# Two wide attention layers join the grouped one in one block; queries first in three banks; unused products beside the norms

## The chip, the cores and the metric

The program runs on the 8 cores of one Trainium2 chip. Core 2b + h works on batch b and on half h of its queries. The metric is the time of one execution in microseconds on the slowest core. The engines of a core run their own instruction streams and wait for one another by semaphores: TensorE (PE), VectorE (DVE), ScalarE (ACT), GpSimd (POOL) and SyncE (SP), which here only issues DMAs. Products land in the 8 banks of PSUM (2 KB per partition each); all else lies in SBUF.

## What is computed

Four layers stand behind one another, on x and ctx of shape (4, 256, 256). Cut to what matters, they are:

```python
x = layer0(x, ctx)      # grouped query attention: 32 heads of 8, out + x, layer norm
# layer 1, two "wide" cross attentions and an MLP:
for wq, bq, wk, bk, wv, bv, wo, bo, bias_k, bias_v, ln in two_sets:
    h = layer_norm(x, ln)
    q = (h @ wq + bq).reshape(b, 256, 16, 128)
    k = (ctx @ wk + bk).reshape(b, 256, 16, 128)
    v = (ctx @ wv + bv).reshape(b, 256, 16, 128)
    k, v = append(k, bias_k), append(v, bias_v)           # a learned 257th key and value
    weights = softmax(q @ k.T / sqrt(128))
    x = x + (weights @ v) @ wo + bo
x = x + gelu(layer_norm(x) @ w_fc1 + b_fc1) @ w_fc2 + b_fc2
x = layer2(x, ctx)      # one head of 256
x = layer3(ctx, x)      # 16 heads of 16 over ctx and x, rms norm, MLP
```

The output is (4, 256, 256) in fp32.

## The kernel before

Each core holds X, its batch's rows, as two tiles of 128 rows by 256 columns. In the wide layers it works on all 256 rows.

Every product of a wide layer is made from a high and a low part of each operand (fp32r, the low part being what the rounding left): high x high, high x low and low x high, which the table TERMS orders. A product over 256 channels is therefore 3 terms times 2 chunks, 6 matmuls of 128 by 256. Queries and keys of one head are 12 matmuls into one bank (`queries_and_keys`, L1509), the values of a pair of heads 12 into another (`values`, L1532), the two score tiles of a head 3 matmuls each (`score`, L1546), in a ring of three banks. Then `turn` transposes the weights (L1557), `context` multiplies with the values (L1569) and `output` projects a pair of heads (L1580) and adds to psO, a bank that keeps its sum over all 16 heads. That bank is started by a product of a row of ones with the output bias, 1 by 512 (L1593).

For each head, ScalarE makes the high part of queries and keys (L1622), the two exponentials (L1635), the high parts of the turned weights and of the context (L1643, L1649); VectorE makes the low part of queries and keys (`low_qk`, L1674), adds the value row to psV and so frees it (`take_v`, L1683), finds the row maxima (L1691), divides by the sums (L1696, L1701) and makes the low parts (L1706, L1712). GpSimd makes the low parts of the weights (L1353, L1336) and values (L1458), and issues one of the two loads of each pair's weights (L1344); SyncE issues the other. Weights of pair g lie in a ring of three, and pairs are numbered 0 to 15 over both layers.

The order of each engine's instructions is written out by hand, as loops over i, 0 to 17: in step i TensorE does score(i), the projections of head i + 2, the transposes of head i - 1, the context of head i - 2, and on some steps the values of a pair and an output. There is no scheduler.

Each stage (the grouped attention of layer 0, each wide layer, the MLP, and so on) is a block of its own. At its end all engines meet at a barrier (rows that read "UNCONDITIONAL_BRANCH" in the order, PEq in the rows of idle time). A stage also takes and gives back its own PSUM banks.

A wide layer starts with the norm of class `Norm`: statistics on VectorE (L112 to L123), the square root on ScalarE (L154) and, behind it, the load of the exponential's table (L155), the normed tiles on VectorE (L130), four transposes (L145), hT with scale and offset on ScalarE (L158), its high and low part on VectorE (L136, L137). TensorE has, beside this, the keys of head 0, the bias product and part of the first pair's values. The layer ends with the addition of psO to X on VectorE (L1733). GQA's last step on VectorE writes X (L1123).

## Time and profile before

| what | us |
| --- | --- |
| median of 3 runs | 334.83 |
| lowest and highest | 334.45, 335.06 |
| the profiled execution, its own time | 335.16 |
| its span on the slowest core (core 0) | 333.4 |
| spans of cores 0 to 7 | 333.4, 331.4, 331.4, 330.1, 331.2, 332.8, 331.5, 332.3 |
| granted TensorE clock of the cores, mean of the span | 0.963 to 0.969 |

The span runs from the first to the last instruction of the core; the execution's own time has 1.8 us more, which lies around it. The profile gives for each engine how long it was busy, and for groups of instructions on one line how long they took (us, or ns for one) and what ended the idle time before them. A granted clock of 1.00 is TensorE's full clock of 2.4 GHz, 0.50 is 1.2 GHz. Times within the span are counted from its start.

### The profile page before, as it was taken

How to read it: one execution, taken by the hardware profiler on the slowest of the kernel's cores; microseconds unless marked ns; L12 is line 12 of the kernel's file. 1: busy time of each engine (PE TensorE's matmuls, PEld its weight loads, DVE VectorE, ACT ScalarE, POOL GpSimd, SP SyncE). 2: the span in 40 equal slices, each digit the busy share in tenths (PEclk: the TensorE clock that was granted, in tenths of full speed). 3: DMA queues.
4: the chain of work that ended last, by engine and by line, in shares of the span. 5: the costliest groups of instructions: out<-in, count | busy, mean ns of one | idle time of the engine just before them, and what ended most of it. 6: DMA issues, size and time to landing. Idle time of an engine off the chain costs nothing. (4 is left out here: it accounts for less than half of the span.)

```text
span 333.4 us, 6610 instructions; the slowest of 8 cores (330.1 to 333.4 us)
## 1 busy us (share of the span) xinstructions
PE 292.1 (88%) x2304; PEld 258.3 (77%) x2304; DVE 211.4 (63%) x576; ACT 197.7 (59%) x532; POOL 152.6 (46%) x204
## 2 busy tenths in 40 slices
PE   5899998689899999987889999999879796988766
PEld 5677776458899999985879999999768674765455
DVE  0489998546788877864378877878540143878320
ACT  8589998244766766665256766666443251687342
POOL 7355952327657788782169577663600202000000
PEclk9979999969999999999599999999999999999969
DMA  4799345052547655563055566991300001500000
GB/s 136 175 337 332 128 147 205 0 161 94 201 147 222 208 188 161 204 220 128 1 188 144 196 205 174 262 328 70 129 1 2 0 0 39 214 0 2 0 3 16
DMA packets 10514, 44.75 MB, mean 134 GB/s; under 512 B 1137, under 2 KB 2161, under 8 KB 9202
## 3 DMA queue, kind: packets, MB, share of 16 engines
q1 hardware_dynamic: 7890, 30.17, 27.5%
q0 software_dynamic: 2448, 13.63, 12.9%
q10 hardware_dynamic: 144, 0.52, 0.6%
q8 instruction: 19, 0.31, 0.4%
q14 instruction: 13, 0.11, 0.1%
HBM read 44.19 MB, written 0.13 MB: 133 GB/s over the span
## 5 line engine op out<-in xcount | busy, mean ns | idle before, releaser
L1635 ACT ACTIVATE wide_psS<-wide_psS,wide_nmax 128x257 f32<-128x257 f32 x64 | 28.4, 444 | 44.8 <-DVE wide_nmax L1691 44.8
L1353 POOL TENSOR_TENSOR wide_qkv<-wide_qkv_full,wide_qkv 128x768 fp32r<-128x768 f32 x22 | 40.1, 1844 | 2.0 <-DMA wide_qkv<-in_qkv 1.8
L1458 POOL TENSOR_TENSOR wide_v<-wide_v_full,wide_v 128x512 fp32r<-128x512 f32 x16 | 20.6, 1288 | 27.4 <-ACT wide_v L1629 27.4
L939 ACT ACTIVATE gqa_Sm<-gqa_Sm,gqa_nmax 128x256 f32<-128x256 f32 x64 | 31.9, 502 | 2.0 <-DVE gqa_nmax L1054 1.7
L1674 DVE SCALAR_TENSOR_TENSOR wide_qk<-wide_psQ,first_a,wide_qk 128x512 fp32r<-128x512 f32 x32 | 23.9, 746 | 11.1 <-ACT wide_qk L1622 11.1
L1569 PE MATMUL wide_psC<-wide_PT,wide_v 128*128 128x256 f32 x192 | 30.4, 294 | 0.0
L1546 PE MATMUL wide_psS<-wide_qk 128*128 128x258 f32 x192 | 29.4, 286 | 0.5 <-DVE wide_Pr L1701 0.5
L1622 ACT ACTIVATE wide_qk<-wide_psQ,first_a 128x512 fp32r<-128x512 f32 x32 | 22.0, 689 | 12.0 <-PE wide_psQ L1509 11.7
L1701 DVE TENSOR_SCALAR wide_Pr<-wide_psS,wide_rec 128x256 f32<-128x256 f32 x64 | 28.0, 480 | 1.1
L1580 PE MATMUL wide_psO<-wide_wo,wide_ctxT 128*128 128x256 f32 x192 | 25.9, 282 | 0.8 <-DVE wide_ctxT L1712 0.8
L1546 PEld LDWEIGHTS wide_psS<-wide_qk 128*128 128x128 f32 x192 | 25.7, 191 | 1.1 <-DVE wide_Pr L1701 0.9
L1691 DVE TENSOR_REDUCE wide_nmax<-wide_psS 128x1 f32<-128x257 f32 x64 | 24.2, 418 | 1.4 <-PE wide_psS L1546 1.4
L1580 PEld LDWEIGHTS wide_psO<-wide_wo,wide_ctxT 128*128 128x128 f32 x192 | 24.0, 189 | 1.2 <-DVE wide_ctxT L1712 1.2
L1569 PEld LDWEIGHTS wide_psC<-wide_PT,wide_v 128*128 128x128 f32 x192 | 24.8, 189 | 0.0
L1509 PE MATMUL wide_psQ<-cT_high,wide_qkv 128*128 128x256 f32 x88 | 18.7, 294 | 6.9 <-PEq L759 3.2
L1336 POOL TENSOR_TENSOR wide_wo<-wide_wo_full,wide_wo 128x512 fp32r<-128x512 f32 x16 | 20.6, 1287 | 8.8 <-ACT wide_wo L1332 8.7
L829 PE MATMUL gqa_psT<-consts,gqa_Sm 128*128 128x128 f32 x128 | 21.2, 290 | 3.1 <-ACT gqa_Sm L939 2.6
L1054 DVE CUSTOM_DVE_ANT_0 gqa_Sm<-gqa_psS,mask 128x256 f32<-128x256 f32 x64 | 23.7, 415 | 0.0
L1706 DVE TENSOR_TENSOR wide_PT<-wide_psT,wide_PT 128x512 fp32r<-128x512 f32 x32 | 21.8, 682 | 2.1 <-ACT wide_PT L1643 2.1
L1557 PE MATMUL wide_psT<-consts,wide_Pr 128*128 128x128 f32 x128 | 19.3, 274 | 2.4 <-DVE wide_PT L1706 2.4
L1696 DVE RECIPROCAL wide_rec<-wide_sums 128x2 f32<-128x2 f32 x32 | 5.3, 166 | 24.1 <-ACT wide_psS L1635 24.1
L1509 PEld LDWEIGHTS wide_psQ<-cT_high,wide_qkv 128*128 128x128 f32 x88 | 13.6, 191 | 9.0 <-issue 4.2
(254 smaller groups left out, 760.3 us busy)
## 6 DMA issues: line engine op xcount, KB each, us to landing
wide_qkv_full<-in_qkv SPq DMA_DIRECT2D x16, 768.0 KB, 4.5
wide_qkv<-in_qkv POOLq DMA_DIRECT2D x11, 768.0 KB, 5.0
wide_wo_full<-in_wo SPq DMA_DIRECT2D x16, 256.0 KB, 3.8
wide_qkv_last<-in_qkv POOLq DMA_DIRECT2D x5, 768.0 KB, 4.7
value_rows<-in_bv SPq DMA_DIRECT2D x2, 1024.0 KB, 11.1
learned_value_rows<-in_bias_v SPq DMA_DIRECT2D x2, 1024.0 KB, 14.8
mlp_w<-in_w_fc SPq DMA_DIRECT2D x2, 1024.0 KB, 12.7
mlp_w<-in_mlp_w SPq DMA_DIRECT2D x2, 1024.0 KB, 7.7
```

The source lines that it names most:

```text
L939: nc.scalar.activation(Sm[:, m % SM, at], Sm[:, m % SM, at], ACT.Exp, bias=nmax[:, m % SM, x:x + 1], scale=-1.0, accum_out=sums[:, m // (2 ...
L1054: nc.vector.tensor_tensor_reduce(Sm[:, m % SM, at], psS[:, m % RING, at], mask[:, qt, :], -1.0, 3.4e38, ALU.add, ALU.min, nmax[:, m % SM, ...
L1353: pool.tensor_tensor(self.qkv[g % self.QKV_RING][:, 1, piece], self.qkv_full[:, g % 2, piece], self.qkv[g % self.QKV_RING][:, 0, piece].bi ...
L1509: ins = nc.tensor.matmul(psQ[:, kind * S:(kind + 1) * S], w.qkv[g % w.QKV_RING][:, x, o:o + P], src[y][:, c, :], start=(x, y, c) == (0, 0, 0),
L1546: ins = nc.tensor.matmul(psS[:, n % RING, 0:KW], qk[:, h % QK, x, qt * P:(qt + 1) * P], qk[:, h % QK, y, S:S + KW], start=(x, y) == (0, 0) ...
L1569: ins = nc.tensor.matmul(psC[:, 0:S], v[:, h // 2 % 2, x, st, o:o + P], PT[:, h % 2, y, st, :], start=(x, y, st) == (0, 0, 0), stop=(x, y, ...
L1580: ins = nc.tensor.matmul(psO[:, t * D:(t + 1) * D], ctxT[:, (2 * p + c) % CTX, x, t * P:(t + 1) * P], w.wo[:, g % w.WO_RING, y, c * D:(c + ...
L1622: nc.scalar.activation(qk[:, h % QK, 0, 0:2 * S], psQ[:, :], ACT.Identity, bias=bq[:, h:h + 1]).then_inc(s.qk_hi, 1)
L1635: nc.scalar.activation(psS[:, n % RING, 0:KS], psS[:, n % RING, 0:KS], ACT.Exp, bias=nmax[:, n % 4:n % 4 + 1], accum_out=sums[:, h % 2, qt ...
L1674: nc.vector.scalar_tensor_tensor(out=qk[:, h % QK, 1, 0:2 * S], in0=psQ[:, :], scalar=bq[:, h:h + 1], in1=qk[:, h % QK, 0, 0:2 * S].bitcas ...
L1691: nc.vector.tensor_reduce(nmax[:, n % 4:n % 4 + 1], psS[:, n % RING, 0:KS], AXX, ALU.max, negate=True).then_inc(s.maxed, 1)
L1701: nc.vector.tensor_scalar(Pr[:, h % 2, qt, :], psS[:, (2 * h + qt) % RING, 0:S], rec[:, h % 2, qt:qt + 1], None, ALU.mult).then_inc(s.norm ...
```

## The change

The grouped attention no longer runs a block of its own but hands back its engines' programs (`Programs`), and one class, `WideHeads`, has the programs of both wide layers, numbered through: heads 0 to 31, pairs 0 to 15. All run in one block, so there is no barrier between the three stages. PSUM is one tile of 8 banks for all of them, and what was the grouped layer's padded queries in SBUF is one tile `shared`, whose space the wide layers use for queries, keys, values and turned weights. SyncE waits for the grouped layer's `finished` semaphore, and GpSimd for `scored` and `finished`. GpSimd makes the learned key's parts of both layers at the beginning.

At the start of a wide layer:

- The queries of its first three heads are made behind one another, each into a bank of its own (psO, psC and psQ). All high-part terms of hT come first (12 matmuls, once `high_ready` is signalled), then those with its low part (6). Keys of the first three heads are made apart: in the first layer before the norm (heads 0 and 1 into psQ, head 2 into psT), together with values(0); for the second layer at the end of the first one.
- `fill` makes 12 products ahead of the norm's transposes and 6 behind them. They go into a score bank that the scores write later, and nothing reads them.
- ScalarE makes the high part of hT directly from the transposes; VectorE makes the full hT from them too (`low_parts`), and then the low part.
- The bias product stands at the head of the first `output`, at i = 4.
- On VectorE, the first take of values stands at i = 1, behind the maximum and the norm of head 0. Before, it stood ahead of the loop. In the first layer, the values of pair 1 are made at i = 0, as before.

At the end of the first wide layer TensorE makes keys 16 and 17 (i = 14), values 8 (i = 15), keys 18 (i = 17) and, behind the last output, values 9 for the second one. All other numbers (rings of 3 for scores and weights, the loads beside the layers) are as before.

```diff
-        if self.parts is not None:
-            for c in range(KC):
-                dve.wait_ge(self.hT_ready, c + 1)
-                link(nc.vector.tensor_copy(self.parts[0][:, c, :], self.hT[:, c, :]))
-                nc.vector.tensor_tensor(self.parts[1][:, c, :], self.hT[:, c, :], self.parts[0][:, c, :].bitcast(F32),
-                                        ALU.subtract).then_inc(self.parts_ready, 1)
+    def low_parts(self, dve):
+        for c in reversed(range(KC)):
+            dve.wait_ge(self.transposed, KC)
+            if c == 0:
+                dve.wait_ge(self.high_ready, 1)
+            self.nc.vector.tensor_scalar(self.hT[:, c, :], self.ps[:, c, 0:self.nt * P], self.scale[:, c:c + 1],
+                                         self.offset[:, c:c + 1], ALU.mult, ALU.add).then_inc(self.hT_ready, 1)
+        for c in reversed(range(KC)):
+            dve.wait_ge(self.hT_ready, KC - c)
+            dve.wait_ge(self.high_ready, c + 1)
+            self.nc.vector.tensor_tensor(self.parts[1][:, c, :], self.hT[:, c, :], self.parts[0][:, c, :].bitcast(F32),
+                                         ALU.subtract).then_inc(self.parts_ready, 1)
...
+        if self.parts is not None:
+            for c in range(KC):
+                act.wait_ge(self.transposed, c + 1)
+                if c == 1:
+                    act.wait_ge(self.hT_ready, 1)
+                scaled(self.parts[0][:, c, :], c).then_inc(self.high_ready, 1)
+            return
...
-            pe.wait_ge(w.qkv_split, 2 * (p0 + 1))
-            keys(0)
-            pe.wait_ge(bo_in, 32)
-            nc.tensor.matmul(psO[:, :], ones, bo_row.unsqueeze(1).broadcast_to([1, NT, D]), start=True, stop=False)
-            normed.tensor(pe)
-            values(0, range(NT // 2))
-            queries(0)
-            values(0, range(NT // 2, NT))
-            queries_and_keys(1)
-            for i in range(H + 2):
-                if i < H:
-                    score(i)
-                for p in values_at(i)[:i == 0]:
-                    values(p)
+LOW_LAST = [(0, 0), (1, 0), (0, 1)]
...
+    FILL = (12, 6)
...
+    def place(self, kind, h):
+        i = h % self.H
+        if kind == "k":
+            return self.psT[:, 0:S] if i == 2 else self.psQ[:, i * S:(i + 1) * S]
+        return (self.psO, self.psC, self.psQ)[i][:, 0:S]
+    def together(self, h):
+        return {0: (h, h + 1), 2: (h,)}[h % self.H]
+    def values_at(self, layer, i):
+        if i == 0:
+            return [1] if layer == 0 else []
+        if layer == 0 and i == self.H - 1:
+            return [self.PAIRS]
+        return [self.PAIRS * layer + (i + 1) // 2] if i % 2 == 1 and 3 <= i < self.H - 1 else []
+    def keys_at(self, layer, i):
+        h = {self.H - 2: self.H, self.H + 1: self.H + 2}.get(i)
+        return [h] if layer == 0 and h else []
...
+        def queries(h0):
+            heads = range(h0, h0 + QK)
+            pe.wait_ge(s.qk_lo, self.job("k", h0))
+            if h0:
+                pe.wait_ge(s.ctx_ready, h0)
+                pe.wait_ge(s.x_added, 1)
+            pe.wait_ge(self.normed[h0 // H].high_ready, KC)
+            for h in heads:
+                project(h, 0, self.place("q", h), h_parts, LOW_LAST[0:2])
+            pe.wait_ge(self.normed[h0 // H].parts_ready, KC)
+            for h in heads:
+                project(h, 0, self.place("q", h), h_parts, LOW_LAST[2:]).then_inc(s.qk_done, 1)
+        def fill(n):
+            for i in range(n):
+                nc.tensor.matmul(psS[:, 2, 0:S], c_parts[0][:, 0, 0:P], c_parts[0][:, 0, 0:S], start=True, stop=True)
...
+        def output(g):
+            if g % PAIRS == 0:
+                layer = g // PAIRS
+                pe.wait_ge(self.bo_in, 32)
+                nc.tensor.matmul(psO, self.ones, self.bo[:, layer * D:(layer + 1) * D].unsqueeze(1)
+                                 .broadcast_to([1, NT, D]), start=True, stop=False)
+            pe.wait_ge(w.wo_split, g + 1)
...
+        pe.wait_ge(self.context_parts.ready, 1)
+        keys(0)
+        values(0)
+        keys(2)
+        for layer in range(2):
+            h0 = H * layer
+            fill(self.FILL[0])
+            self.normed[layer].tensor(pe)
+            fill(self.FILL[1])
+            queries(h0)
+            for i in range(H + 2):
+                if i < H:
+                    score(h0 + i)
+                if i == 0:
+                    for g in self.values_at(layer, i):
+                        values(g)
+                if 3 <= i + 2 < H:
+                    queries_and_keys(h0 + i + 2)
+                if 1 <= i <= H:
+                    turn(h0 + i - 1)
+                for h in self.keys_at(layer, i):
+                    keys(h)
+                if i >= 2:
+                    context(h0 + i - 2)
+                if i > 0:
+                    for g in self.values_at(layer, i):
+                        values(g)
+                for p in self.output_at(i):
+                    output(PAIRS * layer + p)
+            if layer == 0:
+                values(PAIRS + 1)
...
+        high("k", 0)
+        high("k", 2)
+        for layer in range(2):
+            h0 = H * layer
+            self.normed[layer].scalar(act)
+            high("q", h0)
+            high("q", h0 + 1)
+            for i in range(H + 2):
+                if i == 1:
+                    high("q", h0 + 2)
+                    high_v(0 if layer == 0 else PAIRS + 1)
...
+        for layer in range(2):
+            h0 = H * layer
+            self.normed[layer].vector(dve)
+            self.normed[layer].low_parts(dve)
+            if layer == 0:
+                low("k", 0)
+                low("k", 2)
+            low("q", h0)
+            low("q", h0 + 1)
+            for i in range(H + 2):
+                if i == 1:
+                    low("q", h0 + 2)
+                    take_v(0 if layer == 0 else PAIRS + 1)
+                for g in self.values_at(layer, i - 1):
+                    take_v(g)
+                if i < H:
+                    top(h0 + i)
+                    norm(h0 + i)
+                if 3 <= i + 2 < H:
+                    low_qk(h0 + i + 2)
+                if 1 <= i <= H:
+                    low_turned(h0 + i - 1)
+                for h in self.keys_at(layer, i):
+                    low("k", h)
...
+            @block.tensor
+            def _(pe):
+                grouped.tensor(pe)
+                wide.tensor(pe)
```

TensorE at the start of the first wide layer. `cT_high` and `cT_low` are the parts of the context, `wide_hT_high` those of the normed rows, `banks` any PSUM bank, `shared` here the low part of hT or, with 258 columns, queries and keys; L1620 are the unused products. Before:

```order
L1593 MATMUL wide_psO<-wide_bo,consts 128x512 [waits later_rows_in]
L145 MATMUL wide_psS<-consts,wide_norm_xn 128x128 [waits wide1_norm_tile_normed] x2
...
L1532 MATMUL wide_psV<-wide_qkv,cT_high 128x256 [waits wide_qkv_split]
...
L1509 MATMUL wide_psQ<-wide_hT_high,wide_qkv 128x256 [waits wide1_norm_parts_ready]
...
L1509 MATMUL wide_psQ<-cT_high,wide_qkv 128x256 [waits wide_qk_lo]
...
L1546 MATMUL wide_psS<-wide_qk 128x258 [waits wide_extra_key,wide_qk_lo]
L1546 MATMUL wide_psS<-wide_qk 128x258 x5
L1532 MATMUL wide_psV<-wide_qkv,cT_high 128x256 [waits wide_v_taken,wide_qkv_split]
```

And now:

```order
L1620 MATMUL banks<-cT_high 128x256 x12
L162 MATMUL banks<-consts,wide_norm_xn 128x128 [waits wide0_norm_tile_normed] x2
L162 MATMUL banks<-consts,wide_norm_xn 128x128 x2
L1620 MATMUL banks<-cT_high 128x256 x6
L1586 MATMUL banks<-wide_hT_high,wide_qkv 128x256 [waits wide0_norm_high_ready,wide_qk_lo]
L1586 MATMUL banks<-wide_hT_high,wide_qkv 128x256 x11
L1586 MATMUL banks<-shared,wide_qkv 128x256 [waits wide0_norm_parts_ready]
L1586 MATMUL banks<-shared,wide_qkv 128x256 x5
L1649 MATMUL banks<-shared 128x258 [waits wide_extra_key,wide_qk_lo]
L1649 MATMUL banks<-shared 128x258 x5
L1636 MATMUL banks<-wide_qkv,cT_high 128x256 [waits wide_v_taken,wide_qkv_split]
```

The bias product and the values are gone from between the transposes and the queries; the queries wait for `wide_qk_lo`, and values(1) still stand right behind the first score, waiting for `wide_v_taken`.

VectorE in the same place. `wide_nmax` is the row maximum (negated), `wide_Pr` the scaled weights, `wide_v_full` the taken values; L1674 and L1810 are low parts of queries and keys. Before:

```order
L136 CAST wide_hT_high<-wide_hT 128x256 [waits wide1_norm_hT_ready]
L137 TENSOR_TENSOR wide_hT_low<-wide_hT,wide_hT_high 128x256 [waits wide1_norm_small]
...
L1674 SCALAR_TENSOR_TENSOR wide_qk<-wide_psQ,first_a,wide_qk 128x512 [waits wide_qk_hi]
L1683 TENSOR_TENSOR wide_v_full<-wide_psV,value_rows 128x512 [waits wide_v_done]
L1674 SCALAR_TENSOR_TENSOR wide_qk<-wide_psQ,first_a,wide_qk 128x512 [waits wide_qk_hi]
L1691 TENSOR_REDUCE wide_nmax<-wide_psS 128x1 [waits wide_scored] x2
```

And now:

```order
L149 TENSOR_SCALAR wide_hT<-banks,first_a 128x256 [waits wide0_norm_transposed]
L149 TENSOR_SCALAR wide_hT<-banks,first_a 128x256 [waits wide0_norm_high_ready,wide0_norm_transposed]
L154 TENSOR_TENSOR shared<-wide_hT,wide_hT_high 128x256 [waits wide0_norm_high_ready,wide0_norm_hT_ready] x2
L1810 SCALAR_TENSOR_TENSOR shared<-banks,first_a,shared 128x256 [waits wide_qk_hi]
L1810 SCALAR_TENSOR_TENSOR shared<-banks,first_a,shared 128x256
L1810 SCALAR_TENSOR_TENSOR shared<-banks,first_a,shared 128x256 [waits wide_qk_hi] x3
L1836 TENSOR_REDUCE wide_nmax<-banks 128x1 [waits wide_scored] x2
...
L1846 TENSOR_SCALAR wide_Pr<-banks,wide_rec 128x256 [waits wide_rec_ready]
...
L1810 SCALAR_TENSOR_TENSOR shared<-banks,first_a,shared 128x256 [waits wide_qk_hi]
L1829 TENSOR_TENSOR wide_v_full<-banks,value_rows 128x512 [waits value_rows_ready,wide_v_done]
L1829 TENSOR_TENSOR wide_v_full<-banks,value_rows 128x512 [waits wide_v_done]
```

The take of the first values has moved from ahead of the first maximum to behind head 0's scaled weights and the third head's low part; the low parts of keys 0 and 1 stand behind those of hT.

TensorE at the end of the first wide layer, before:

```order
L1569 MATMUL wide_psC<-wide_PT,wide_v 128x256 x5
L1580 MATMUL wide_psO<-wide_wo,wide_ctxT 128x256 [waits wide_ctx_ready,wide_wo_split]
L1580 MATMUL wide_psO<-wide_wo,wide_ctxT 128x256 x5
L1580 MATMUL wide_psO<-wide_wo,wide_ctxT 128x256 [waits wide_ctx_ready]
L1580 MATMUL wide_psO<-wide_wo,wide_ctxT 128x256 x5
L1428 UNCONDITIONAL_BRANCH
L1493 UNCONDITIONAL_BRANCH [waits barrier_Pool_Activation_PE_DVE_SP_release]
L1509 MATMUL wide_psQ<-cT_high,wide_qkv_last 128x256 [waits wide_qkv_split]
```

And now:

```order
L1586 MATMUL banks<-cT_high,wide_qkv 128x256 [waits wide_pt_lo,wide_qkv_split]
...
L1672 MATMUL banks<-shared 128x256 x5
...
L1689 MATMUL banks<-wide_wo,wide_ctxT 128x256 [waits wide_ctx_ready]
L1689 MATMUL banks<-wide_wo,wide_ctxT 128x256 x5
L1636 MATMUL banks<-wide_qkv,cT_high 128x256 [waits wide_v_taken,wide_qkv_split]
...
L1620 MATMUL banks<-cT_high 128x256 x12
L162 MATMUL banks<-consts,wide_norm_xn 128x128 [waits wide1_norm_tile_normed] x2
```

Keys of head 18 (L1586) now stand ahead of the last context and output, values(9) (L1636) and the unused products behind them, and the barrier is gone.

## Rows read from the trace of the kernel before

**Rows 1.** The page's first line: the span of the slowest core.

```profile
span 333.4 us, 6610 instructions; the slowest of 8 cores (330.1 to 333.4 us)
```

**Rows 2.** Windows of core 0: us; busy us (and instructions) by engine; PEclk, DMA, GB/s.

```profile
core 0: us, PE busy (x) PEld busy (x) DVE busy (x) ACT busy (x) POOL busy (x), PEclk, DMA share, GB/s
62.80:66.00 3.20, 0.03 (x1) 0.06 (x1) 2.76 (x10) 0.75 (x4) 0.22 (x7) 1.00 0.00 0
69.00:73.00 4.00, 3.60 (x16) 3.19 (x16) 1.35 (x4) 1.02 (x2) 0.00 (x0) 0.50 0.64 204
100.00:110.00 10.00, 10.00 (x85) 9.84 (x85) 7.66 (x19) 6.58 (x19) 8.15 (x10) 1.00 0.66 195
159.20:165.00 5.80, 5.49 (x24) 5.19 (x25) 1.35 (x2) 1.30 (x2) 0.00 (x0) 0.50 0.00 1
```

**Rows 3.** Timeline, core 0, first wide start: start, us, engine, line [idle before <-releaser].

```profile
64.64 0.88 DVE L1123 SCALAR_TENSOR_TENSOR X<-gqa_centred,gqa_rstd,first_rows 128x256 f32<-128x256 f32 x2
65.82 0.75 DVE L112 BATCH_NORM_STATS2 wide_norm_stats<-X 128x6 f32<-128x256 f32 x2 [0.30 <-PEq L759]
67.12 2.07 PE L1593 MATMUL wide_psO<-wide_bo,consts 1*128 1x512 f32 x2
67.34 1.28 ACT L155 ACT_TABLE_LOAD   x1
67.56 0.74 DVE L130 TENSOR_SCALAR wide_norm_xn<-X,wide_norm_mv,wide_norm_rstd 128x256 f32<-128x256 f32 x2
69.84 1.02 ACT L158 ACTIVATE wide_hT<-wide_psS,first_a 128x256 f32<-128x256 f32 x2 [1.01 <-PE wide_psS L145]
76.58 0.88 PE L1546 MATMUL wide_psS<-wide_qk 128*128 128x258 f32 x6
78.17 0.74 DVE L1691 TENSOR_REDUCE wide_nmax<-wide_psS 128x1 f32<-128x257 f32 x2
79.87 0.88 DVE L1701 TENSOR_SCALAR wide_Pr<-wide_psS,wide_rec 128x256 f32<-128x256 f32 x2
81.65 0.68 DVE L1683 TENSOR_TENSOR wide_v_full<-wide_psV,value_rows 128x512 f32<-128x512 f32 x1
86.00 0.75 DVE L1691 TENSOR_REDUCE wide_nmax<-wide_psS 128x1 f32<-128x257 f32 x2
```

**Rows 4.** Timeline, TensorE of core 0, a steady stretch at full clock.

```profile
91.95 0.62 PE L1532 MATMUL wide_psV<-wide_qkv_last,cT_high 128*128 128x256 f32 x4
...
93.32 0.89 PE L1546 MATMUL wide_psS<-wide_qk 128*128 128x258 f32 x6
94.04 0.41 PE L1509 MATMUL wide_psQ<-cT_high,wide_qkv 128*128 128x256 f32 x2
...
95.47 0.60 PE L1557 MATMUL wide_psT<-consts,wide_Pr 128*128 128x128 f32 x4
```

**Rows 5.** Timeline, core 0, start of the second wide layer.

```profile
153.20 0.69 DVE L1733 TENSOR_TENSOR X<-wide_psO,X 128x512 f32<-128x512 f32 x1 [1.06 <-PE wide_psO L1580]
...
155.08 1.12 PE L1593 MATMUL wide_psO<-wide_bo,consts 1*128 1x512 f32 x2
...
174.78 0.75 DVE L1691 TENSOR_REDUCE wide_nmax<-wide_psS 128x1 f32<-128x257 f32 x2
```

**Rows 6.** Timeline, core 0, end of the first wide layer (PEld: weight loads).

```profile
137.01 3.65 POOL L1353 TENSOR_TENSOR wide_qkv_last<-wide_qkv_full,wide_qkv_last 128x768 fp32r<-128x768 f32 x2
139.27 0.87 PE L1546 MATMUL wide_psS<-wide_qk 128*128 128x258 f32 x6
144.11 0.42 PEld L1557 LDWEIGHTS wide_psT<-consts,wide_Pr 128*128 128x128 f32 x4 [0.63 <-issue]
147.61 0.42 PEld L1557 LDWEIGHTS wide_psT<-consts,wide_Pr 128*128 128x128 f32 x4 [0.90 <-DVE wide_Pr L1701]
```

**Rows 7.** Timeline, VectorE of core 3, start of the second wide layer.

```profile
152.00 0.69 DVE L1733 TENSOR_TENSOR X<-wide_psO,X 128x512 f32<-128x512 f32 x1 [1.06 <-PE wide_psO L1580]
...
172.05 0.75 DVE L1691 TENSOR_REDUCE wide_nmax<-wide_psS 128x1 f32<-128x257 f32 x2
```

**Rows 8.** Groups by line, core 0: busy us, mean ns of one, idle before.

```profile
L1712 DVE SCALAR_TENSOR_TENSOR wide_ctxT<-wide_psC,first_a,wide_ctxT 128x256 fp32r<-128x256 f32 x32 | 15.3, 479 | 3.4 <-ACT wide_ctxT L1649 3.3
```

## What is predicted

> **What bounds the kernel now.** I read four views. First the page: the slowest core spans 333.4 us, the others end up to 3.3 us sooner [rows 1], so core 0 sets the time and a gain on it alone is worth only what the next core leaves. Then the windows: in the steady part of a wide layer TensorE is busy 10.00 of 10.00 us at a granted clock of 1.00, while VectorE has 7.66, ScalarE 6.58 and GpSimd 8.15 [rows 2]. There every matmul more costs its length, and one less gives it back. Third, the two starts of the wide layers, where TensorE is not the bound: a chain VectorE, ScalarE, TensorE runs from X to the first heads. The windows show its second trait: after 62.8 to 66.0 us, in which TensorE worked 0.03 us, the clock in 69 to 73 us is 0.50 (1.2 of 2.4 GHz), and the same in 159.2 to 165 us of the second start [rows 2]. Last, the end of the first wide layer, where TensorE waits in holes of 0.4 to 0.9 us [rows 6]. GQA's body, the MLP and the last two layers are the same instructions as before, and I give them no change.
>
> I price each start to one mark: the third head's row maximum. From there on TensorE has work without a hole that the change touches.
>
> **Prices.** From consecutive starts in the steady stretch at full clock [rows 4]: one pair's values, 12 matmuls, 93.32 - 91.95 = 1.37 us; a score of 6, 0.72 us; queries and keys of one head, 12 matmuls, 95.47 - 94.04 = 1.43 us, so about 0.118 us for one and 0.72 for 6. At half clock each doubles. A VectorE operation of 256 columns from PSUM is 0.48 us [rows 8], a take of the values 0.68, a ScalarE high part 1.02 / 2 = 0.51 us [rows 3].
>
> **First start, the norm.** Before, X's last step ends at 65.52 and the statistics start at 65.82 [rows 3]: the barrier costs 0.3 us, now gone. But ScalarE now has three key high parts to make first (30 matmuls at 0.118 from about 62.8, where TensorE fell idle, end at 66.4, and 0.5 to 0.7 us follow), so its square root comes at about 67.1, as before, and the normed tiles end at about 68.4 (before 68.30). The barrier's gain is eaten. The transposes no longer stand behind the bias matmul, which ran from 67.12 to 69.19 [rows 3]: they end near 68.8. ScalarE is held until 68.95 by its table load of 1.28 us [rows 3], then makes the high parts directly (before it made hT at 69.84 and VectorE cast it). With the two VectorE operations between them these end at 70.1, the low parts at 70.9.
>
> **First start, the queries.** They wait for the low parts of keys 0 and 1 too, and those two operations stand behind the norm's on VectorE: 70.9 + 2 x 0.48 = 71.8 us. 12 high-term matmuls take 1.41, the first head's pair of low terms 0.24 and 0.2 to its signal, ScalarE 0.5, VectorE 0.5: score 0 starts at about 74.8 us, against 76.58 [rows 3]. That is 1.8 us earlier.
>
> **The new wait.** TensorE's next instruction is values(1), which needs the bank of values(0), freed by take_v(0). Before, that take ran ahead of all maxima. Now it stands on VectorE behind head 0's maximum, norm and query 2. Before, the row maximum starts at 78.17 and the scaled rows at 79.87, 1.70 later, for 0.88 us [rows 3]. So: 74.8 + 0.55 to the maximum, + 1.70 + 0.88, + 0.45 for query 2, + 0.68 for the take = 79.05. TensorE ends score 0 at 75.5 and stands for 3.5 us, with score 1 and all else queued behind values(1). At full clock values(1) end at 80.4 and their take starts at 80.6. Before, that take at 81.65 stood 4.35 us ahead of the third maximum at 86.00 [rows 3]: so 84.95 against 86.00, a gain of 1.05 us.
>
> But 3.5 us without work is as long as the hole of 62.8 to 66.0 us, behind which the clock fell to 0.50 [rows 2]. At half clock values(1) cost 1.37 more, the score and the projections of head 3 up to another 1.25: the third maximum comes at 86.4 to 87.65, a loss of 0.4 to 1.65. I take a loss of **0.9 us**, since this hole is the nearest row to the one that did it; bounds +1.05 and -1.65.
>
> Of such a hole the Trainium skill speaks too ("TensorE: Matmul & The Clock Gate", section "HAM oscillation — how this bites in real kernels"): a pause between bursts drops the clock, and the next burst pays at half rate. It speaks against this order, whatever the 18 unused products ahead of the queries do; by it the start is a loss, by the row at full clock a gain of 1.05.
>
> A second rule bears on the new operation that makes hT on VectorE. Two operations from SBUF take 0.74 us (67.56), two of the same kind from PSUM 0.88 (79.87) [rows 3]. The Trainium skill, "VectorE: DVE Perf Modes", section "Why PSUM operands drop a tier", says that a PSUM operand holds fp32 at the slowest rate. The trace agrees; the sum would be 0.14 less if the SBUF row held.
>
> **The bias matmul**, 1 row by 512, took 2.07 us at half clock and 1.12 at full [rows 3, 5], in the norm's shadow. Now it comes with the first output product at i = 4, where TensorE has no idle time: **-1.0 us in each wide layer** (bounds 0 and 1.12).
>
> **The end of the first wide layer.** Keys 16 and 17 (12 matmuls), values 8 (12) and key 18 (6) come in ahead of its last outputs: 1.43 + 1.37 + 0.72 = 3.5 us. Holes of 0.63 and 0.90 us stand nearby [rows 6], of which they fill up to 1.4 or so: **-2.1 us** (bounds -1.4 for a fit in all later holes, too, and -3.5 for none). GpSimd's low part of weights 8 ends at 140.66 [rows 6], just when the score from 139.27 is over, so this adds no wait. Values 9 and the 12 products behind the last output lie in the next norm's shadow.
>
> So the add to X, 153.20 before, comes 0.9 + 1.0 + 2.1 = 4.0 us later.
>
> **Second start**, from E, the add's start. Before, the third maximum is at 174.78, E + 21.6 [rows 5]; on core 3 it is 172.05 - 152.00 = 20.05 [rows 7]. Now no barrier, and the table is loaded beforehand: tiles normed at E + 3.3, transposed at 3.75, ScalarE free of its table load at 3.8, high parts at 4.95. The queries wait for these alone (keys long there): 1.41 + 0.24 + 0.2 + 0.5 + 0.5 gives score 16 at E + 7.9. Values 8 and 9 are already made, so there is no stall as in the first start. First maximum E + 8.35; then 1.70 + 0.88 and 0.48 for query 18 put the take at 11.4; from a take to the third maximum are 4.35, and I add 0.3 for the order on ScalarE: E + 16.1. A gain of 5.5 us on core 0, 4.0 on core 3. TensorE is again idle for pieces of 0.6 to 1.6 us here, and the unused products may or may not hold the clock; the queries at half clock cost 1.4. I take 0.5 off (bounds 0 and 2.0): **+5.0** on core 0, and +3.5 to 4.5 elsewhere. Bias: -1.0.
>
> **The sum.** Core 0: -0.9 - 1.0 - 2.1 + 5.0 - 1.0 = 0.0. The other cores gain less at the second start and end 0.5 to 1.5 us later than before, from 332.8 down (the table of times): the slowest ends about 0.5 later than 333.4. Own time 335.16 + 0.5 = 335.65; the profiled run stands 0.33 above the median of 334.83, so **335.3 us**. Its own bounds: best +1.05 - 1.4 + 5.5 = about 5 us, worst -1.65 - 1.1 - 3.5 + 3.5 - 1.1 = about -3.9.
>
> **Rivals.**
> 1. *The clock holds.* The unused products keep TensorE granted at 1.00 through both starts. First start +1.05 - 1.0 - 2.1, second +5.5 - 1.0: 2.4 us faster on core 0, 0.5 less on the slowest: 332.9 us. For it: 18 products fill the norm. Against it: none of them stands in the 3.5 us behind score 0.
> 2. *The moved work is free.* TensorE's 10.00 of 10.00 [rows 2] is partly modelled, and GpSimd at 8.15 may pace it; then the bias costs nothing and the projections 1.4: -0.9 - 1.4 + 5.0 = 2.7 faster on core 0, 0.5 less on the slowest: 332.6 us.
> 3. *Slower: the stall starves the clock.* The mechanism decides at the hole between score 0 and values(1): if it draws half clock from there to head 3's projections, the first start loses 1.65, and the same at the second start leaves +3.5. With -2.1 and -2.0: -2.25 on core 0, 0.5 more on the slowest: 337.6 us. [...]
> 4. *The change doesn't do what it says*: the starts are bounded by the weights' low parts on GpSimd (8.15 of 10.00 us busy [rows 2]) rather than by the chain I read, nothing of it gets shorter, and the time stays at 334.8.
>
> **Chances.** Forecast (335.3, a spread of some 2 us) 0.45, rival 1 0.20, rival 2 0.12, rival 3 0.18, rival 4 0.05. A measurement can tell 0.2%, 0.67 us: 334.16 to 335.50 is no change. Faster: 0.13 + 0.18 + 0.07 = 0.38. Same: 0.14 + 0.02 + 0.04 + 0.04 = 0.24. Slower: 0.18 + 0.01 + 0.18 + 0.01 = 0.38. The range 332.0 to 338.0 takes in all the cases' centres and leaves out about 0.2, the tails towards 330 and 339.
>
> **What would show it.** In the trace after: score 0 some 10.2 us behind the start of X's last step (before 11.9); a hole of about 3.5 us on TensorE behind it, released by the take of the values; the granted clock right behind it (0.50 for the forecast, 1.00 for rival 1); a bias matmul of 1.1 us in each layer with no idle time around it; from X's add to the third maximum 16 us in place of 21.6; the first layer's end 2 us longer. The forecast is wrong if the hole is under 2 us, if the clock stays at 1.00 there, or if the two starts together give less than 2 us or more than 7.

## The result and the profile after

The changed kernel takes 339.12 us in the median of 4 executions (337.65 to 339.34), the kernel before 334.64 of 4: a ratio of 1.0129, interval 1.0092 to 1.0166. It is slower, and outside the range of 332 to 338. A longer series on one chip (below) gave 339.75 against 333.66, ratio 1.0169 (1.0138 to 1.0200). In some executions the cores of one die run at a lower clock and take longer; every median, mean and ratio here leaves those out.

The page of the changed kernel begins (as [rows 1]):

```profile
span 335.6 us, 6704 instructions; the slowest of 8 cores (331.7 to 335.6 us)
```

The first start on core 0 of this execution, in the timeline's columns, answers to [rows 3]; the last two rows are the bias product and what follows it:

```profile
63.53 0.88 DVE L1152 SCALAR_TENSOR_TENSOR X<-gqa_centred,gqa_rstd,first_rows 128x256 f32<-128x256 f32 x2
64.44 0.75 DVE L121 BATCH_NORM_STATS2 wide_norm_stats<-X 128x6 f32<-128x256 f32 x2
66.63 0.87 PE L162 MATMUL banks<-consts,wide_norm_xn 128*128 128x128 f32 x4
70.44 2.35 PE L1586 MATMUL banks<-wide_hT_high,wide_qkv 128*128 128x256 f32 x12 [2.23 <-DVE shared L1810]
72.59 1.48 PE L1586 MATMUL banks<-shared,wide_qkv 128*128 128x256 f32 x6
74.31 1.10 PE L1649 MATMUL banks<-shared 128*128 128x258 f32 x6 [0.23 <-DVE shared L1810]
77.99 0.68 DVE L1829 TENSOR_TENSOR wide_v_full<-banks,value_rows 128x512 f32<-128x512 f32 x1
78.82 1.19 PE L1636 MATMUL banks<-wide_qkv,cT_high 128*128 128x256 f32 x4 [3.41 <-DVE wide_v_full L1829]
87.32 0.75 DVE L1836 TENSOR_REDUCE wide_nmax<-banks 128x1 f32<-128x257 f32 x2
98.11 1.12 PE L1681 MATMUL banks<-wide_bo,consts 1*128 1x512 f32 x2
99.16 1.66 PE L1689 MATMUL banks<-wide_wo,wide_ctxT 128*128 128x256 f32 x12
```

Score 0 starts 10.8 us behind X's step, 11.9 before. Then TensorE stands for 3.41 us, released by the take at 77.99; in two profiled executions this hole is 3.31 to 3.41 us on all 16 cores. The windows of the same core, with the columns of [rows 2], show what follows:

```profile
75.30:78.80 3.50, 0.11 (x1) 0.01 (x1) 2.60 (x7) 1.48 (x6) 1.07 (x1) 0.89 0.58 212
78.80:82.20 3.40, 3.38 (x16) 3.40 (x17) 0.45 (x1) 0.53 (x1) 2.80 (x2) 0.50 0.00 0
100.00:110.00 10.00, 10.00 (x89) 10.00 (x88) 7.59 (x19) 6.24 (x16) 7.15 (x10) 1.00 0.57 183
160.00:166.00 6.00, 4.55 (x33) 3.92 (x33) 3.14 (x8) 2.88 (x6) 1.07 (x2) 1.00 0.00 0
170.50:173.00 2.50, 2.50 (x14) 2.50 (x13) 1.52 (x5) 1.97 (x7) 0.00 (x0) 0.50 0.56 202
```

After the hole the clock is 0.50. It is 0.50 already in the queries ahead of the hole on core 0 (71.2 to 74.6 us), behind the wait of 2.23 us, and so on 8 of the 16 cores of two executions; on the others, as on core 3, the same 12 matmuls run at 1.00:

```profile
70.40 1.68 PE L1586 MATMUL banks<-wide_hT_high,wide_qkv 128*128 128x256 f32 x12 [2.24 <-DVE shared L1810]
```

At the second start the clock is 1.00 where it was 0.50, and falls only behind the first head's maximum, at 166 to 171 us. That start, on core 0 (as [rows 5]):

```profile
157.32 0.69 DVE L1889 TENSOR_TENSOR X<-banks,X 128x512 f32<-128x512 f32 x1 [1.05 <-PE banks L1689]
162.49 1.18 PE L1586 MATMUL banks<-wide_hT_high,wide_qkv_last 128*128 128x256 f32 x8 [0.68 <-ACT wide_hT_high L175]
165.46 1.35 PE L1649 MATMUL banks<-shared 128*128 128x258 f32 x9 [0.61 <-DVE shared L1810]
173.97 0.75 DVE L1836 TENSOR_REDUCE wide_nmax<-banks 128x1 f32<-128x257 f32 x2
```

From the add to the third head's maximum are 16.65 us in place of 21.58.

The same marks were read from the starts of these rows on every core. The table has the mean of the eight cores in us; for the kernel before and for the changed one it is the mean of two profiled executions each, for the others (experiments, below) of one.

| kernel | X to first max | X to third max | to add of X | add to first max | add to third max | to second add | to the end |
| --- | --- | --- | --- | --- | --- | --- | --- |
| before | 13.56 | 21.40 | 67.20 | 12.84 | 20.70 | 67.46 | 90.72 |
| changed | 11.12 | 22.84 | 70.07 | 8.79 | 16.98 | 68.57 | 91.78 |
| e1 take first | 11.33 | 18.61 | 70.06 | 8.79 | 16.82 | 68.30 | 92.18 |
| e2 no unused | 12.23 | 23.77 | 70.09 | 10.26 | 18.45 | 68.08 | 91.64 |
| e3 bias by norm | 12.44 | 24.24 | 69.03 | 9.56 | 17.49 | 67.22 | 90.86 |
| e4 short moved | 11.13 | 22.78 | 69.17 | 8.78 | 16.69 | 68.10 | 90.78 |
| e6 three mended | 9.64 | 16.89 | 69.00 | 9.11 | 17.16 | 67.37 | 90.78 |
| e7 before, late take | 13.61 | 27.72 | 67.18 | 12.63 | 20.48 | 67.47 | 91.35 |
| e10 small parts | 11.00 | 22.62 | 70.08 | 8.79 | 16.98 | 68.23 | 92.08 |
| e11 keys by norm | 9.63 | 16.89 | 67.09 | 15.08 | 22.58 | 67.28 | 91.82 |
| e12 root first | 9.63 | 16.88 | 67.06 | 9.53 | 17.01 | 67.17 | 91.21 |
| e13 mended, no unused | 10.57 | 17.88 | 69.06 | 9.91 | 17.98 | 67.00 | 91.70 |

Changed against before, in columns 2, 3, 5, 6 and 7: +1.44 + 2.87 - 3.72 + 1.11 + 1.06 = +2.76 us. The stretch ahead of X's step is the same in the mean (63.5 us in both), but moves on one core by up to 1.8 us between two executions: on core 0 X's step came at 64.64 before and at 63.53 now.

### The profile page after: what moved, and what is told of

Same layout as the page of the kernel before. It is cut to its first block and busy times, and to the rows that moved or that the text cites. A ratio compares the mean times of both kernels' runs of the same rounds, so it can differ in the third digit from the quotient of the medians.

```text
span 335.6 us, 6704 instructions; the slowest of 8 cores (331.7 to 335.6 us)
## 1 busy us (share of the span) xinstructions
PE 296.5 (88%) x2340; PEld 263.5 (79%) x2340; DVE 213.4 (64%) x582; ACT 199.2 (59%) x538; POOL 152.8 (46%) x198
## 5 line engine op out<-in xcount | busy, mean ns | idle before, releaser
L1758 ACT ACTIVATE banks<-banks,wide_nmax 128x257 f32<-128x257 f32 x64 | 28.4, 444 | 45.6 <-DVE wide_nmax L1836 45.6
L1649 PE MATMUL banks<-shared 128*128 128x258 f32 x192 | 30.1, 294 | 2.7 <-DVE wide_Pr L1846 1.8
L1672 PE MATMUL banks<-shared 128*128 128x256 f32 x192 | 30.3, 294 | 0.0
L1649 PEld LDWEIGHTS banks<-shared 128*128 128x128 f32 x192 | 26.5, 199 | 3.5 <-DVE wide_Pr L1846 2.0
L1846 DVE TENSOR_SCALAR wide_Pr<-banks,wide_rec 128x256 f32<-128x256 f32 x64 | 28.0, 480 | 1.4 <-DVE wide_rec L1841 0.3
L1836 DVE TENSOR_REDUCE wide_nmax<-banks 128x1 f32<-128x257 f32 x64 | 24.4, 419 | 3.7 <-PE banks L1649 3.7
L1689 PE MATMUL banks<-wide_wo,wide_ctxT 128*128 128x256 f32 x192 | 25.7, 282 | 0.8 <-DVE wide_ctxT L1857 0.8
L1689 PEld LDWEIGHTS banks<-wide_wo,wide_ctxT 128*128 128x128 f32 x192 | 23.7, 189 | 2.7 <-issue 1.5
L1672 PEld LDWEIGHTS banks<-shared 128*128 128x128 f32 x192 | 24.7, 189 | 0.0
L1083 DVE CUSTOM_DVE_ANT_0 gqa_Sm<-banks,mask 128x256 f32<-128x256 f32 x64 | 23.7, 414 | 0.0
L1851 DVE TENSOR_TENSOR shared<-banks,shared 128x512 fp32r<-128x512 f32 x32 | 21.8, 681 | 2.0 <-ACT shared L1766 2.0
## 6 DMA issues: line engine op xcount, KB each, us to landing
mlp_w<-in_w_fc SPq DMA_DIRECT2D x2, 1024.0 KB, 10.8
```

The lines of the kernel that those rows point to most:

```text
L1083: nc.vector.tensor_tensor_reduce(Sm[:, m % SM, at], psS[:, m % RING, at], mask[:, qt, :], -1.0, 3.4e38, ALU.add, ALU.min, nmax[:, m % SM, ...
L1649: ins = nc.tensor.matmul(psS[:, n % RING, 0:self.KW], qk[:, h % QK, x, qt * P:(qt + 1) * P], qk[:, h % QK, y, S:S + self.KW], start=(x, y) ...
L1672: ins = nc.tensor.matmul(psC[:, 0:S], v[:, h // 2 % 2, x, st, o:o + P], PT[:, h % 2, y, st, :], start=(x, y, st) == (0, 0, 0), stop=(x, y, ...
L1689: ins = nc.tensor.matmul(psO[:, t * D:(t + 1) * D], ctxT[:, h % H % CTX, x, t * P:(t + 1) * P], w.wo[:, g % w.WO_RING, y, c * D:(c + 1) * ...
L1758: nc.scalar.activation(psS[:, n % RING, 0:self.KS], psS[:, n % RING, 0:self.KS], ACT.Exp, bias=self.nmax[:, n % 4:n % 4 + 1], accum_out=se ...
L1836: nc.vector.tensor_reduce(self.nmax[:, n % 4:n % 4 + 1], psS[:, n % RING, 0:self.KS], AXX, ALU.max, negate=True).then_inc(s.maxed, 1)
```

## The experiments

Each ran beside the kernel before on its chip: a0, e1, e2 and e3 on one, e4, e6 and e7 on a second, e10 and e11 on a third, e12 and e13 on a fourth. Differences in us between kernels of two chips are therefore rougher than ratios.

**The changed kernel again** (no edit).

> The changed kernel once more, beside the others and with more rounds. Theory (its per-core sum): mean span of its cores about 2 us over that of the kernel before, the slowest core 2 to 4 us over, because the half-clock stretches fall differently on the eight cores from run to run; 338 to 339.5 us. Rival (the 339.12 was a draw of four): 336.5 to 337.5 us, as the first profiled execution suggests.

Measured: 339.75 us, the kernel before 333.66. The mean core span is 333.9 against 330.5 (17 executions of before, 6 of this), so +3.4; the slowest core stands 3.4 over that mean, before only 1.5: another +1.9. The total is where the theory put it or just above; its two parts were both put too low (2 for the mean core, 2 to 4 for the slowest, which is 5.3 over). The rival fell: the first profiled execution, 337.65, was the shortest of the first four.

**The take first.**

```diff
             self.normed[layer].low_parts(dve)
...
+            if layer == 0:
+                take_v(0)
             low("q", h0)
...
-                    take_v(0 if layer == 0 else PAIRS + 1)
+                    if layer == 1:
+                        take_v(PAIRS + 1)
```

> VectorE takes the first pair's values ahead of the first head's low part and maximum, as the kernel before does; nothing else changed. Theory (the take behind head 0's norm makes the 3.4 us hole behind score 0, and the hole the half clock behind it): the hole goes to under 0.5 us, no half clock from 76 to 84 us, X to third maximum from 22.9 to about 19.2 us, 3.5 us less than the changed kernel: 335.5. Rival (the clock falls there anyway, because TensorE idles 2 to 3 us before the queries): the hole goes, but half clock stays for 3 to 7 us, 1.5 to 2 us less: 337.3. Rival (another wait takes its place on ScalarE or VectorE): within 0.5 us of the changed kernel.

Measured: 333.61 us, ratio to before 0.9976 (0.9947 to 1.0004), 6.1 less than the changed kernel. Timeline of its core 0:

```profile
69.98 0.68 DVE L1829 TENSOR_TENSOR wide_v_full<-banks,value_rows 128x512 f32<-128x512 f32 x1
73.61 1.09 PE L1649 MATMUL banks<-shared 128*128 128x258 f32 x6 [0.23 <-DVE shared L1810]
74.54 0.63 PE L1636 MATMUL banks<-wide_qkv,cT_high 128*128 128x256 f32 x4
81.63 0.75 DVE L1836 TENSOR_REDUCE wide_nmax<-banks 128x1 f32<-128x257 f32 x2
```

And a window of the same core:

```profile
75.00:78.50 3.50, 3.05 (x25) 2.67 (x24) 2.74 (x8) 1.91 (x7) 2.38 (x3) 1.00 0.60 205
```

The take lies in idle time, values(1) follow the score, and the clock behind it is 1.00. X to third maximum is 4.2 us shorter, 0.5 more than expected. Half clock is left in the queries ahead of score 0 on 6 of 8 cores, so the first rival was right that it falls there too, behind a wait of 2.2 us, but the hole's own share is gone. The total fell by 1.9 more than the start; it is not settled where, and it changes from execution to execution: the profiled ones differ by 4.3 in their mean core spans, all executions by 5.5.

**No unused products** (FILL = (0, 0)).

> Both counts of unused products set to zero. Theory (they don't reach the holes that count, neither the 2.2 us ahead of the queries nor the 3.4 us behind score 0): X to third maximum within 1 us of 22.9, the second start within 1 us of 16.9, total within 0.7 us of the changed kernel. Rival (they hold the clock through the norm): without them the queries, score 0 and the second start run at half clock, 1.4 to 2 us more in each start: 341 to 343 us.

Measured: 340.28 us, 0.5 more than the changed kernel, as the theory has it. But the theory missed at the second start, which is 1.5 us longer, and the mean core span grew by 1.8 (335.7); the first start grew by 0.9. Windows of its core 0 at the first and the second start:

```profile
69.00:73.00 4.00, 3.14 (x14) 3.14 (x15) 1.20 (x4) 0.00 (x0) 0.00 (x0) 0.50 0.00 0
160.00:164.00 4.00, 2.61 (x14) 2.42 (x12) 1.77 (x4) 1.19 (x3) 0.00 (x0) 0.56 0.00 0
```

**The bias product beside the norm.**

```diff
-        return (self.psO, self.psC, self.psQ)[i][:, 0:S]
+        return (self.psS[:, 2], self.psC, self.psQ)[i][:, 0:S]
...
             fill(self.FILL[0])
+            if layer == 0:
+                pe.wait_ge(self.bo_in, 32)
+            else:
+                pe.wait_ge(s.x_added, 1)
+            nc.tensor.matmul(psO, self.ones, self.bo[:, layer * D:(layer + 1) * D].unsqueeze(1)
+                             .broadcast_to([1, NT, D]), start=True, stop=False)
             self.normed[layer].tensor(pe)
```

> The bias product goes back beside the norm, between the first 12 unused products and the transposes; to keep its bank free, the first head's queries go into the third score bank. Theory (at the first output TensorE has no idle time, so each product costs its 1.0 us): max3 to the add of X 1.0 us shorter in each wide layer, and since xn is not ready when it runs, nothing is lost in the first start; 2.0 us less than the changed kernel: 337. Rival (it is hidden at i = 4): within 0.5 us of the changed kernel. Rival (it pushes the transposes back by up to 1 us in each start): no gain.

Measured: 337.41 us. Both mechanisms are there. The steady parts are 1.04 and 1.35 us shorter; the second number is a mean over cores of which single ones took up to 3 us more in the changed kernel, and between the cores' medians (68.1 and 67.05) it is 1.0 as well. The first maxima come 1.3 and 0.8 us later, since the transposes do, as on its core 0:

```profile
66.03 1.12 PE L1699 MATMUL banks<-wide_bo,consts 1*128 1x512 f32 x2
67.08 0.66 PE L162 MATMUL banks<-consts,wide_norm_xn 128*128 128x128 f32 x4
```

X's step is at 62.98 there, so the transposes come 4.1 us behind it, 3.1 in the changed kernel. The expectation's reason (xn not ready) was wrong.

**Short moved projections.**

```diff
+                if h0 < H:
+                    ins = project(h, 1, self.place("k", h), c_parts, LOW_LAST)
+                else:
+                    ins = nc.tensor.matmul(self.place("k", h), w.qkv[g % w.QKV_RING][:, 0, o:o + P],
+                                           c_parts[0][:, 0, :], start=True, stop=True)
...
+                for x, y in TERMS[0:1] if g == PAIRS else TERMS:
+                    for c in range(1 if g == PAIRS else KC):
```

> Of the projections that moved to the end of the first wide layer, 22 of 30 matmuls are left out (keys 16 to 18 have 1 matmul each in place of 6, values 8 has 2 of 12... that is 5 in place of 30 for these four, 25 left out), so the heads that use them are not the reference's. Theory (they stand where TensorE is the bound, but partly in holes): third maximum to the add of X goes from 70.1 to about 68.3 us (2.1 x 25 / 30 less), total 1.8 us less than the changed kernel. Rival (all of it on the path): 2.9 us less. Rival (hidden): nothing.

Measured: 334.63 us, ratio 1.0018 (0.9989 to 1.0048), third maximum to add 69.17: 25 matmuls less gave 0.9 us there, half of what was expected. The total fell by 5.1 us (mean core span 2.9), more than that place can give: 0.5 stands in the second layer's steady part and 1.0 behind the second add, neither of which the edit touches. So small an edit can't be priced by the total.

**The kernel before with the late take.**

```diff
             low_qk(0)
-            take_v(0)
+            if layer == 1:
+                take_v(0)
             low_qk(1)
...
                     norm(i)
+                if layer == 0 and i == 0:
+                    take_v(0)
```

and the same for `high_v(0)` on ScalarE, behind the exponentials of head 0.

> The kernel before with one part of the change alone: in its first wide layer VectorE takes the first pair's values only behind head 0's scaled rows, and ScalarE makes their high part behind head 0's exponentials. Theory (this order alone makes the hole, and half clock follows it): TensorE stands 3 us or more behind score 0, half clock behind that, X to third maximum from 21.6 to 25 or 26 us, total 3.5 to 5 us more than the kernel before: 337.2 to 338.7. Rival (what idles TensorE in the changed kernel is the joined start, not the take): within 1 us of the kernel before.

Measured: 339.82 us against 334.14, ratio 1.0161 (1.0130 to 1.0191). Timeline of its core 0, and a window behind it:

```profile
76.13 0.87 PE L1546 MATMUL wide_psS<-wide_qk 128*128 128x258 f32 x6
81.04 0.71 PE L1532 MATMUL wide_psV<-wide_qkv,cT_high 128*128 128x256 f32 x4 [4.04 <-DVE wide_v_full L1686]
81.00:86.00 5.00, 4.96 (x29) 4.99 (x30) 0.00 (x0) 0.89 (x2) 3.30 (x4) 0.66 0.10 15
```

The late take (with ScalarE's high part behind it) makes the hole in the old kernel too, and half clock again, from 81.8 to 85.2 us on this core. X to third maximum grows from 21.2 us (the second profile of before) to 27.7, more than the 25 to 26 expected. It costs about as much as the whole change: 5.7 us.

**The kernel before again**, one profiled execution.

> The kernel before once more, for a second profiled execution. Its first had core spans of 330.1 to 333.4, 331.8 in the mean, while its 17 later executions have 330.5 in the mean. Theory (that first execution was a long one in places where the clock falls by chance): mean span 330 to 331 us, the two starts of the wide layers like before (X to third maximum 21.6, X's add to third maximum 20.9 in the mean, each within 0.5), the rest of the difference in where the half-clock stretches lie. Rival (the layers' starts vary by 1 us by themselves): then the comparison of the starts is worth less.

Measured: a mean span of 330.3 us against 331.8 in the first profile. Each of the two starts is 0.4 us shorter in the mean, the stretch to the end 0.3. So a single profile tells a start's mean to about 0.5 us.

**Three places mended**: the take first, the bias product behind the transposes, and

```diff
         def queries(h0):
-            pe.wait_ge(s.qk_lo, self.job("k", h0))
...
             for h in heads:
+                if h == h0 + 2:
+                    pe.wait_ge(s.qk_lo, self.job("k", h0))
                 project(h, 0, self.place("q", h), h_parts, LOW_LAST[0:2])
```

> Three edits of the changed kernel at once, with the full computation: the take of the first values ahead of head 0's low part; the wait for the low parts of keys 0 and 1 only ahead of the third head's queries; the bias product behind the transposes, in the place where TensorE waits for the high parts (the first head's queries in the third score bank). Theory: against the kernel with the take alone (333.8) the queries start 1.0 us earlier in the first start, and each layer's steady part is 1.0 us shorter; 330.8 us, 3 less than the kernel before. Rival (the bias delays the queries, as it delayed the transposes when it stood ahead of them, or the clock takes the gain): 332.5 to 334.

Measured: 329.43 us, ratio 0.9862 (0.9822 to 0.9902). X to first maximum is 1.7 us shorter than with the take alone, where 1.0 was expected, and on all eight cores 16.9 to the third; the steady parts are 1.1 and 0.9 us shorter. No core has half clock in the first start any more, where 6 of 8 had it in the queries with the take alone. Core 0 at the first and the second start:

```profile
69.00:76.00 7.00, 6.09 (x46) 5.27 (x44) 5.32 (x14) 2.73 (x8) 2.88 (x3) 1.00 0.31 91
160.00:166.00 6.00, 4.86 (x25) 4.62 (x25) 4.52 (x12) 3.21 (x9) 0.30 (x2) 0.72 0.74 253
```

At the second start 6 of 8 cores still have half clock, behind the first maximum as in the changed kernel, and that start is 0.3 us longer than with the take alone. Which of the two edits ahead of the queries (the later wait, the bias product that fills part of it) holds the clock in the first start was not tried apart.

**Small parts on ScalarE and VectorE.**

```diff
+                n = 8 if kind == "k" and h >= self.H else S
+                to = slice(to.start, to.start + n)
```

(on both engines, and likewise 8 columns for the take and the high part of values 8).

> The changed kernel with all its matmuls, but ScalarE and VectorE treat only 8 columns in place of 256 of keys 16 to 18 and of each row tile of values 8 (so layer two's first heads are not the reference's). It asks what else than the matmuls makes the end of the first wide layer longer: of 2.87 us there, 1.03 went with the bias product and 0.90 with 25 of 30 matmuls. Theory (the chain of ScalarE and VectorE has no room there, so their six operations on three keys and two on the values cost the other 0.9): third maximum to the add of X from 70.1 to 69.2 us. Rival (they lie beside TensorE's work): 70.0 to 70.1.

Measured: 338.63 us, third maximum to add 70.08. The theory fell; these operations cost nothing by themselves.

**Keys and values beside the second norm.**

```diff
-        keys(0)
-        values(0)
-        keys(2)
         for layer in range(2):
             h0 = H * layer
-            fill(self.FILL[0])
+            keys(h0)
+            values(PAIRS * layer)
+            keys(h0 + 2)
+            if layer == 0:
+                fill(self.FILL[0])
```

> The three mended places and, on top, the projections for the second wide layer (keys 16 to 18, values 8: 30 matmuls) taken out of the first layer's end and put beside the second norm, where the unused products were; values 9 behind score 16, and VectorE takes values 8 ahead of the first maximum: the second layer starts just like the first. The full computation. Theory: 30 matmuls take 3.5 us from the last output on and end when the normed tiles come (3.3 us behind the add), so they are free there; third maximum to the add 67.2 in place of 69.0 us, second start within 0.5 us of 17.2; total 1.8 us less than the three mended places: 327.6. Rival (they hold back the transposes, ScalarE's square root stands behind the keys' high parts): second start 1 us longer, 328.6. Rival (half clock falls into the second start): no gain.

Measured: 334.44 us, ratio 1.0019 (0.9987 to 1.0052). The layer's end is back at 67.09, but the second start takes 22.6, 5.4 us more than with three places mended. ScalarE of its core 0, where the add is at 146.83:

```profile
150.36 0.47 ACT L1734 ACTIVATE shared<-banks,first_a 128x256 fp32r<-128x256 f32 x1 [1.28 <-PE banks L1583]
150.85 1.28 ACT L169 ACT_TABLE_LOAD   x1
152.26 0.19 ACT L171 ACTIVATE wide_norm_sd<-wide_norm_ms 128x2 f32<-128x2 f32 x1
```

The load of the root's table waits behind key 18, and the root comes 5.4 us behind the add. It came at 2.0 in the changed kernel and with three places mended, so 3.4 us are the root's; the rest comes with half clock, which all 8 cores have within 153 to 162 us, the last rival's case.

**The root first**: in the second layer ScalarE loads the table, then treats keys 16 and 17, the root, the normed rows, key 18.

> As the kernel with the keys beside the norm, but ScalarE loads the square root's table before it waits for keys 16 and 17, and makes the high part of key 18 behind those of the normed rows; TensorE makes key 18 ahead of values 8. The full computation. The kernel before this one had its square root 5.4 us behind the add instead of 2.2, since the table load of 1.28 us stood behind a wait for the last key. Theory: that order was all that cost the second start 5.4 us; root at 2.3, add to third maximum at 17.2 to 17.8 us, third maximum to the add 67.1; total 1.5 to 2 us less than the three mended places (329.4): 327.7. Rival (30 real matmuls, whose last ends 3.2 us behind the add, hold back the transposes, or half clock comes): 329 or more.

Measured: 327.14 us, ratio to before 0.9806 (0.9778 to 0.9833). Its ScalarE, core 0:

```profile
145.53 1.28 ACT L169 ACT_TABLE_LOAD   x1
148.46 0.84 ACT L1739 ACTIVATE shared<-banks,first_a 128x256 fp32r<-128x256 f32 x2 [1.43 <-PE banks L1585]
149.18 0.20 ACT L173 ACTIVATE wide_norm_sd<-wide_norm_ms 128x2 f32<-128x2 f32 x1
```

The second start is 17.0 on every core, no core has half clock in either start, and the layer's end is 67.06. With the full computation this kernel is faster than both.

**Three places mended, no unused products.**

> The three mended places without the unused products. In the changed kernel leaving them out made the score 1.1 us later in the first start and 1.5 in the second, and 1.7 us longer over the mean of the cores. Theory (they hold the clock over the norm, in both kernels): X to first maximum 9.6 to about 10.7, add to first maximum 9.1 to 10.6 us, total 2.5 us more: 331.9. Rival (with the holes mended they do nothing): within 0.5 us of 329.4.

Measured: 331.12 us, ratio to before 0.9935 (0.9908 to 0.9962). That is 1.7 us more than the three mended places had on another chip (an estimate of 2.4 by the two ratios); mean core span 327.3 against 325.4. The first maxima came 0.9 and 0.8 us later, the second by half of what was expected. All 8 cores have half clock in the first start, where none had it with the unused products.

## Why the prediction was wrong

**The direction of the terms held, their total did not.** Its own steps, in us (minus is later, as there); measured are the means of eight cores of two profiles each, unless core 0 is named:

| step | predicted | measured |
| --- | --- | --- |
| first start | -0.9 (+1.05 to -1.65) on core 0 | -1.44 mean; -2.43 on core 0 (first profiles) |
| bias product, each layer | -1.0 | -1.04, -1.03 (e3 against changed; the second by the cores' medians) |
| bias and projections, first layer | -3.1 | -2.87 |
| second start | +5.0 on core 0, +3.5 to 4.5 elsewhere | +4.93 on core 0 (first profiles), +3.72 mean |
| stages behind | 0 | -1.06 |
| the slowest core beyond the sum of core 0 | -0.5 | -1.9 beyond the mean core |

**The new wait was right.** It named the hole behind score 0 (3.5 us, measured 3.41), its releaser and the half clock behind it; there the rule of the Trainium skill, "TensorE: Matmul & The Clock Gate", section "HAM oscillation — how this bites in real kernels", and the trace agree (0.50 behind 3.41 us without work). e1 and e7 show it from both sides: the first take placed behind head 0's norm is worth 4.2 us to the third maximum in the changed kernel and 6.5 in the old one, about 6 us of the whole. Without it the change would have been even with the kernel before (e1). None of the prediction's signs of being wrong came: the hole is over 2 us, the clock falls there, and the two starts together give 3.72 - 1.44 = 2.3 us.

**The first start was mis-sized.** The term of 0.9 was too small by 0.5. The sum let the 18 matmuls of the queries run at full clock; on core 0 the first 12 took 72.59 - 70.44 = 2.15 us, where it had put 1.41. The 8 of 16 cores with half clock there reach the first maximum 11.64 us behind X's step, the others 10.58: half of 1.06 us is the missing 0.5. The prediction had a clock fall only behind its hole of 3.5 us, but it fell behind the wait of 2.23 us too, on half of the cores; in e6, where that wait is gone, on none. (Two smaller slips: 84.95 + 1.37 + 1.25 is 87.57 and not 87.65; and the barrier's gain was not eaten, as the normed tiles end 3.4 us behind X's step on core 0 where the sum had 3.8.) Rival 3, with 1.65 for this start, was the nearer one there; its 337.6 was nearest in all, and it had been given 0.18. Its second start, +3.5 with half clock in it, is near the 3.72 too. That it is still below the measured time has the reasons that follow: it too gives the stages behind nothing and the slowest core 0.5.

**What failed most is the step from the parts to the time.** First, the sentence "Own time 335.16 + 0.5 = 335.65" stands on one execution of before and on core 0. On core 0 the five terms did come to almost nothing in the first profiles, in a way the prediction did not have: -2.43 - 2.80 + 4.93 - 0.02 and, behind the second add, +0.61 make +0.3, where it said 0.0. Over 17 executions the cores' mean span of before is 330.5 us; in the profiled one it was 331.8. The sum for the mean core would have been -0.9 - 1.0 - 2.1 + 4.0 - 1.0 = 1.0 us later; two profiles of each kernel give 2.8, all executions 3.4. Second, the maximum over eight cores: the prediction gave the slowest core 0.5 us without a row for it, and in the executions it moved from 1.5 to 3.4 us above the mean. Of 5.3 us in the long series (means 333.98 and 339.32) this is 1.9, the mean core 3.4; another 0.1 lies outside of the spans.

**The stages behind were given no change, and this step failed too.** At the second add the timelines of core 0, two rows of before and two of the changed kernel, read:

```profile
242.74 0.69 DVE L1733 TENSOR_TENSOR X<-wide_psO,X 128x512 f32<-128x512 f32 x1 [1.06 <-PE wide_psO L1580]
243.73 0.75 DVE L112 BATCH_NORM_STATS2 mlp_norm_stats<-X 128x6 f32<-128x256 f32 x2 [0.30 <-PEq L1428]
241.95 0.69 DVE L1889 TENSOR_TENSOR X<-banks,X 128x512 f32<-128x512 f32 x1 [1.07 <-PE banks L1689]
243.19 0.75 DVE L121 BATCH_NORM_STATS2 mlp_norm_stats<-X 128x6 f32<-128x256 f32 x2 [0.55 <-PEq L2233]
```

The statistics come 1.24 us behind the add in place of 0.99, so 0.25 us is the joined block's own end. The rest is half clock in code that didn't change, on some cores only, as on core 2, one of the two slowest:

```profile
266.50:273.00 6.50, 5.89 (x15) 4.22 (x14) 1.50 (x5) 2.20 (x5) 0.00 (x0) 0.51 0.00 0
```

Of the 16 core executions of the changed kernel in two profiles, 9 have such a stretch between 222 and 275 us; of before 2 of 16. Over all profiles of all kernels, the 45 core executions with one take 91.5 to 95.0 us from the second add to the end, 92.6 in the mean, the 67 without 89.9 to 91.4, 90.6 in the mean. So 7 more of 16 at 2.0 us each are 0.9 us, which with the 0.25 accounts for the 1.06. Why more of them fall there is open. It is not the longer hole before the MLP alone: e3, e4 and e6 have that hole too, and 1, 1 and 2 cores of 8 with a stretch (the other edits of the changed kernel 3 to 5), and e7, the old kernel with its barriers, has 3. No run changed that hole by itself.

**The moved projections** cost what was forecast, but not by one engine's bill. Bias 1.04 (e3); all 30 matmuls with their parts 1.9 (e6 against e12: 69.00 to 67.06); of that, 25 matmuls alone give 0.9 (e4), the parts alone nothing (e10). The remaining 1.0 went only when both were gone, with the last 5 matmuls (an estimate of 0.6 at 0.118 each); whether the rest is waits between the engines, and which, was not tried.

**The rivals.** That the clock holds through both starts (rival 1) is refuted by the windows, though the unused products do something: 1.8 us of the mean core span in the changed kernel (e2), 1.9 in the mended one (e13). The prediction was undecided on them ("may or may not hold the clock"): without them all 8 cores have half clock in the second start of the changed kernel (e2), with them none ahead of the first maximum, and that is 1.5 us of the 3.7. That the moved work is free (rival 2) fell for the bias product and for the projections. That nothing gets shorter, as GpSimd bounds the starts (rival 4), fell with the second start, 3.7 us shorter.

## What to carry to other kernels

When a bank's take moves back on one engine, read who is next on the engine that waits for the bank, and what stands behind it in its fixed order: here one instruction of 0.68 us, moved past a head's norm, cost about 6 us. Real work that the next stage needs anyway filled the second norm here at no cost (e12), but a wait for it must not stand ahead of a table load or a root on the chain (e11 against e12: 7 us by the medians, on two chips). A forecast for eight cores needs the mean core and the slowest one separately, from several executions; the terms for the mean can be nearly right and the time still miss.

## What the hardware did that was not expected

Products that nothing reads bought 1.7 us of the median in the mended kernel, 2.4 by the ratios (e6 and e13, on two chips, each against before: 0.9862 and 0.9935). The mean granted clock of all cores and executions was 0.967 before and in the changed kernel, 0.979 with the take first, 0.981 with the three places mended and 0.985 with the root first (e12): the kernels that were mended were also granted more clock, and how much of their gain is clock and how much is work was not taken apart. And in code that is the same in all kernels, from the second add to the end, single cores took between 89.9 and 95.0 us, and those without a half-clock stretch ahead of 275 us never more than 91.4.
